# Two norms in rows on ScalarE with a shift from VectorE, and a root and three splits moved in the queues

### Which function is being tuned?

```python
# in the scan layer: g = y * z, y the scan, z the gate
mu, var = jnp.mean(g, -1), jnp.var(g, -1)
ln = (g - mu) / jnp.sqrt(var + LN_EPS) * gamma + beta      # norm 1
...
x = x + ga * scan_layer(h)
h = _layernorm(x, axis=-1) * (1 + cb) + sb                 # norm 2
x = x + gb * two_layers(h)      # qkv projections, local attention, gated FFN
```

### What does the change do?

ScalarE applies norm 2 of sequence 2 and norm 1 of sequence 3, as root * x + shift, with shift = -mean * root from VectorE. The root of norm 1 of sequence 3 comes earlier in ScalarE's list, and `h_hi.2` and `w1_hi.1` later; on GpSimd `h_lo.2` comes after `q_unit0.0`.

```diff
 scalar:
-  v_sb0.0 b_rstd2.2 wq_hi.1 qk_sq0.1 v_sb1.1 qk_sq1.1 b_hB.2 kT1.0 h_hi.2 qT1.0 kT0.0 w1_hi.1 qk_ln.1 qk_r.1
-  qk_r2.1 qT0.0 b_rstd1.3 s_exp1.0 qk_sq0.2 s_exp0.0 kT0.1 qk_sq1.2 qT0.1 qT1.1 pT10.0 qk_ln.2 qk_r.2 qk_r2.2
-  pT11.0 b_hB.3 v_sb0.1 pT01.0
+  v_sb0.0 b_rstd2.2 wq_hi.1 b_xn2.2 qk_sq0.1 v_sb1.1 qk_sq1.1 b_rstd1.3 b_hB.2 kT1.0 qT1.0 kT0.0 h_hi.2 b_xn1.3
+  qk_ln.1 qk_r.1 qk_r2.1 qT0.0 s_exp1.0 qk_sq0.2 s_exp0.0 kT0.1 qk_sq1.2 qT0.1 qT1.1 pT10.0 qk_ln.2 qk_r.2
+  qk_r2.2 pT11.0 b_hB.3 v_sb0.1 w1_hi.1 pT01.0
 vector:
-  b_st1.3 rot_u1.0 rot_w1.0 b_xn2.2 rot1.0 qk_ss0.1 b_ag1.3 rot_u0.1 qk_ss1.1 rot_w0.1 rot_u1.1 rot_w1.1
-  s_max1.0 b_xn1.3 rot1.1
+  b_st1.3 rot_u1.0 b_sh2.2 rot_w1.0 rot1.0 qk_ss0.1 b_ag1.3 rot_u0.1 qk_ss1.1 rot_w0.1 b_sh1.3 rot_u1.1 rot_w1.1
+  s_max1.0 rot1.1
 gpsimd:
-  qk_clip.0 h_lo.1 qk_na.0 rot0.0 qk_nb.0 qk_nc.0 k_unit1.0 q_unit1.0 k_unit0.0 h_lo.2 q_unit0.0 qk_clip.1
+  qk_clip.0 h_lo.1 qk_na.0 rot0.0 qk_nb.0 qk_nc.0 k_unit1.0 q_unit1.0 k_unit0.0 q_unit0.0 h_lo.2 qk_clip.1
...
 the step b_xn on ScalarE:
+            def b_normalised(u, k):
+                r = scan_work(u)["tanh" if k == 1 else "rstd"]
+                act.wait_ge(sig[f"b_sh{k}"], 1)
+                for t in range(TILES):
+                    tok = slice(TILE * t, TILE * t + TILE)
+                    last = f(r[:, tok], seq(f"b_rows{k}", u)[:, tok], ACT.Identity, scale=b_root_row[:, k - 1, u, t:t + 1],
+                             bias=b_shift[:, k - 1, u, t:t + 1])
+                last.then_inc(sig[f"b_xn{k}"], 1)
...
 the step b_sh on VectorE:
+            def b_shifts(u, k):
+                dve.wait_ge(sig[f"b_rstd{k}"], u + 1)
+                v.scalar_tensor_tensor(b_shift[:, k - 1, u, :], b_mv[:, k - 1, u, :, 0], -1.0, b_root_row[:, k - 1, u, :], ALU.mult, ALU.mult)\
+                    .then_inc(sig[f"b_sh{k}"], 1)
```

More of the change, by code:

```diff
@@ L86 @@
         table_exp.0 b_rstd1.2 b_rstd2.1 qk_sq1.0 qk_sq0.0 w1_hi.0 b_hB.1 h_hi.1 b_xs.3 qk_ln.0 qk_r.0 qk_r2.0 v_sb1.0
-        v_sb0.0 b_rstd2.2 wq_hi.1 qk_sq0.1 v_sb1.1 qk_sq1.1 b_hB.2 kT1.0 h_hi.2 qT1.0 kT0.0 w1_hi.1 qk_ln.1 qk_r.1
-        qk_r2.1 qT0.0 b_rstd1.3 s_exp1.0 qk_sq0.2 s_exp0.0 kT0.1 qk_sq1.2 qT0.1 qT1.1 pT10.0 qk_ln.2 qk_r.2 qk_r2.2
-        pT11.0 b_hB.3 v_sb0.1 pT01.0 s_exp0.1 qk_sq0.3 oT0.0 s_exp1.1 qk_sq1.3 qT1.2 kT1.2 pT01.1 qT0.2 pT00.1 pT10.1
-        v_sb0.2 kT0.2 qk_ln.3 qk_r.3 qk_r2.3 pT11.1 v_sb0.3 oT0.1 s_exp0.2 s_exp1.2 table_gelu.0 c_gelu1.0 c_gelu2.0
@@ new lines @@
+        qk_r2.2 pT11.0 b_hB.3 v_sb0.1 w1_hi.1 pT01.0 s_exp0.1 qk_sq0.3 oT0.0 s_exp1.1 qk_sq1.3 qT1.2 kT1.2 pT01.1
+        qT0.2 pT00.1 pT10.1 v_sb0.2 kT0.2 qk_ln.3 qk_r.3 qk_r2.3 pT11.1 v_sb0.3 oT0.1 s_exp0.2 s_exp1.2 table_gelu.0
+        c_gelu1.0 c_gelu2.0 kT1.3 c_gelu0.0 pT01.2 pT00.2 pT11.2 table_exp.0 s_exp0.3 oT0.2 oT1.2 qk_sq1.4 s_exp1.3
+        v_sb1.4 table_gelu.0 c_gelu0.1 c_gelu1.1 c_gelu2.1 c_hi.2 qk_sq0.4 h_hi.5 c_gelu2.2 pT01.3 c_gelu0.2 c_gelu1.2
+        table_exp.0 qk_ln.4 qk_r.4 qk_r2.4 qk_sq0.5 qk_sq1.5 pT10.3 pT11.3 oT0.3 qk_ln.5 oT1.3 qk_r.5 qk_r2.5 qT0.4
@@ new lines @@
+        kT0.4 h_hi.6 kT1.4 qT1.4 v_sb0.4 s_exp0.4 qk_sq0.6 s_exp1.4 v_sb1.5 qk_sq1.6 qT0.5 kT0.5 table_gelu.0
+        c_gelu1.3 c_gelu0.3 kT1.5 c_gelu2.3 table_exp.0 qk_ln.6 qT1.5 pT00.4 qk_r.6 qk_r2.6 s_exp0.5 pT11.4 qk_sq0.7
+        oT0.4 s_exp1.5 qk_sq1.7 pT00.5 qT0.6 v_sb1.6 kT0.6 kT1.6 qk_ln.7 qk_r.7 v_sb0.6 pT10.5 pT11.5 qk_r2.7 pT01.5
+        s_exp0.6 s_exp1.6 v_sb0.7 oT1.5 pT00.6 pT10.6 pT01.6 s_exp0.7 s_exp1.7 c_hi.4 pT00.7 pT11.7 pT10.7
+        table_gelu.0 c_gelu1.4 c_gelu2.4 oT0.7 c_gelu0.4 c_gelu0.5 c_gelu1.5 c_gelu2.5 c_hi.7 c_gelu1.6 c_gelu2.6
@@ L100 @@
+        c_gelu0.6 c_gelu0.7 c_gelu2.7 c_gelu1.7""",
     "vector": """
@@ L104 @@
         b_w.3 b_ag2.1 b1_set.0 b_scan.3 b_xn1.2 b_xn2.1 qk_ss1.0 b_x1.2 qk_ss0.0 rot_u0.0 b_st2.2 rot_w0.0 b_ag2.2
-        b_st1.3 rot_u1.0 rot_w1.0 b_xn2.2 rot1.0 qk_ss0.1 b_ag1.3 rot_u0.1 qk_ss1.1 rot_w0.1 rot_u1.1 rot_w1.1
-        s_max1.0 b_xn1.3 rot1.1 s_max0.0 s_rec1.0 b1_set.1 b_x1.3 qk_ss0.2 rot_u0.2 b_st2.3 rot_w0.2 b_ag2.3 qk_ss1.2
-        s_rec0.0 b_xn2.3 rot_u1.2 rot_w1.2 h_hi.3 kT1.1 s_max0.1 pT00.0 oT1.0 rot0.2 s_max1.1 s_rec0.1 qk_ss0.3
-        rot_u0.3 rot_w0.3 s_rec1.1 x_attn.0 qk_ss1.3 c_st.0 rot_u1.3 c_ag.0 rot_w1.3 v_sb1.2 w1_lo.0 rot1.3 s_max0.2
@@ L109 @@
[L109 to L118, removed]
@@ L119 @@
-        c_lo.5 c_act0.4 c_ag.6 x_attn.7 c_xn.6 c_st.7 c_ag.7 c_hi.6 c_lo.6 x_ffn.4 c_xn.7 c_act1.5 c_act0.5 c_act2.5
-        c_lo.7 o_comp.0 c_act0.6 x_ffn.5 c_act2.6 c_act1.6 o_comp.1 c_act0.7 c_act2.7 c_act1.7 x_ffn.6 o_comp.2
-        x_ffn.7 o_comp.3""",
+        b_st1.3 rot_u1.0 b_sh2.2 rot_w1.0 rot1.0 qk_ss0.1 b_ag1.3 rot_u0.1 qk_ss1.1 rot_w0.1 b_sh1.3 rot_u1.1 rot_w1.1
+        s_max1.0 rot1.1 s_max0.0 s_rec1.0 b1_set.1 b_x1.3 qk_ss0.2 rot_u0.2 b_st2.3 rot_w0.2 b_ag2.3 qk_ss1.2 s_rec0.0
@@ new lines @@
+        b_xn2.3 rot_u1.2 rot_w1.2 h_hi.3 kT1.1 s_max0.1 pT00.0 oT1.0 rot0.2 s_max1.1 s_rec0.1 qk_ss0.3 rot_u0.3
+        rot_w0.3 s_rec1.1 x_attn.0 qk_ss1.3 c_st.0 rot_u1.3 c_ag.0 rot_w1.3 v_sb1.2 w1_lo.0 rot1.3 s_max0.2 oT1.1
+        c_xn.0 s_max1.2 k_unit0.3 s_rec0.2 q_unit1.3 x_attn.1 c_hi.0 c_lo.0 v_sb1.3 s_rec1.2 c_st.1 kT0.3 qT0.3 c_ag.1
+        c_act1.0 qT1.3 c_act0.0 c_act2.0 pT10.2 s_max0.3 c_xn.1 w1_lo.1 x_ffn.0 h_hi.4 h_lo.4 s_max1.3 s_rec0.3 c_hi.1
+        c_lo.1 rot_u1.4 x_attn.2 rot_w1.4 c_st.2 c_ag.2 qk_ss1.4 s_rec1.3 c_xn.2 c_act0.1 c_act1.1 c_act2.1 pT00.3
@@ new lines @@
+        c_lo.2 x_ffn.1 rot_u0.4 qk_ss0.4 rot_w0.4 c_act0.2 c_act2.2 rot0.4 c_act1.2 qk_ss0.5 qk_ss1.5 rot_u0.5 x_ffn.2
+        q_unit1.4 rot_w0.5 rot_u1.5 x_attn.3 rot_w1.5 c_st.3 c_ag.3 s_max0.4 h_lo.6 c_xn.3 s_max1.4 c_hi.3 s_rec0.4
+        c_lo.3 v_sb0.5 rot_u0.6 qk_ss0.6 s_rec1.4 rot_w0.6 rot_u1.6 rot_w1.6 qk_ss1.6 c_act0.3 c_act1.3 c_act2.3
+        s_max0.5 x_ffn.3 h_hi.7 pT01.4 pT10.4 s_rec0.5 s_max1.5 rot_u0.7 rot_w0.7 qk_ss0.7 s_rec1.5 oT1.4 qk_ss1.7
+        rot_u1.7 rot_w1.7 qT1.6 rot1.7 s_max0.6 q_unit1.7 s_max1.6 oT0.5 s_rec0.6 v_sb1.7 kT0.7 x_attn.4 qT1.7 qT0.7
@@ L122 @@
+        s_rec1.6 s_norm1.6 kT1.7 s_max0.7 pT11.6 s_max1.7 c_st.4 c_ag.4 oT1.6 s_rec0.7 oT0.6 c_xn.4 s_rec1.7 x_attn.5
+        s_norm1.7 c_lo.4 c_st.5 pT01.7 c_ag.5 x_attn.6 c_act1.4 c_xn.5 c_act2.4 oT1.7 c_st.6 c_hi.5 c_lo.5 c_act0.4
+        c_ag.6 x_attn.7 c_xn.6 c_st.7 c_ag.7 c_hi.6 c_lo.6 x_ffn.4 c_xn.7 c_act1.5 c_act0.5 c_act2.5 c_lo.7 o_comp.0
+        c_act0.6 x_ffn.5 c_act2.6 c_act1.6 o_comp.1 c_act0.7 c_act2.7 c_act1.7 x_ffn.6 o_comp.2 x_ffn.7 o_comp.3""",
     "gpsimd": """
         consts_set.0 b_rstd0.2 b_rstd0.3 b_g.0 b_rstd1.0 b_xh.0 b_xh.1 b_g.2 wq_lo.0 b_g.3 b_xh.2 rot_set.0 rot_set.1
-        qk_clip.0 h_lo.1 qk_na.0 rot0.0 qk_nb.0 qk_nc.0 k_unit1.0 q_unit1.0 k_unit0.0 h_lo.2 q_unit0.0 qk_clip.1
+        qk_clip.0 h_lo.1 qk_na.0 rot0.0 qk_nb.0 qk_nc.0 k_unit1.0 q_unit1.0 k_unit0.0 q_unit0.0 h_lo.2 qk_clip.1
@@ L213, in build @@
         b_root_row = sb("b_root_row", [128, 2, SEQS, TILES])
+        b_shift = sb("b_shift", [128, 2, SEQS, TILES])
         idf = sb("idf", [128, 128])
@@ L830, in _ @@
                 step[f"b_rstd{k}"] = lambda u, k=k: b_root(u, k)
+                step[f"b_xn{k}"] = lambda u, k=k: b_normalised(u, k)
             for k in range(3):
@@ L1181, in _ @@
                 step[f"b_xn{k}"] = lambda u, k=k: b_normalised(u, k)
+                step[f"b_sh{k}"] = lambda u, k=k: b_shifts(u, k)
             for k in range(3):
```

### What does the profiler show before the change?

One profiled execution on the slowest core, in us unless ns is written; L12 is line 12 of the kernel. 1 busy time (PEld: TensorE's weight loads), 2 busy tenths in 40 slices (PEclk: granted clock), 3 DMA queues, 4 the chain that ended last, 5 costly groups with the idle time before them and its releaser, 6 DMA issues. The chain is left out here.

```text
span 193.6 us, 5644 instructions; the slowest of 8 cores (192.3 to 193.6 us)
## 1 busy us (share of the span) xinstructions
PE 180.3 (93%) x1960; PEld 144.2 (74%) x1960; DVE 168.8 (87%) x343; ACT 150.7 (78%) x461; POOL 123.3 (64%) x149
## 2 busy tenths in 40 slices
PE   7989995997889999999999999899999999999992
PEld 5676673695668778798787886787888888887970
DVE  2488999999999989998799999799599998857895
ACT  4279899878987997998896983999999889581520
POOL 2044949769998999788326678999898830511100
PEclk9999999699999999999999999999999999999999
DMA  4796540200001101120000000211000201000011
GB/s 98 156 305 179 220 160 4 54 5 0 0 3 31 28 2 29 32 54 3 0 2 3 0 3 2 58 26 30 3 0 20 44 19 39 2 3 0 3 54 54
DMA packets 4909, 8.37 MB, mean 43 GB/s; under 512 B 1041, under 2 KB 2706, under 8 KB 4882
## 3 DMA queue, kind: packets, MB, share of 16 engines
q1 hardware_dynamic: 4594, 7.89, 15.1%
q10 hardware_dynamic: 288, 0.13, 0.4%
HBM read 5.40 MB, written 0.52 MB: 31 GB/s over the span
## 5 line engine op out<-in xcount | busy, mean ns | idle before, releaser
L769 ACT ACTIVATE prob<-ps,nmax 128x128 f32<-128x128 f32 x128 | 45.0, 400 | 1.7 <-DVE nmax L1049 1.7
L1320 POOL TENSOR_TENSOR qk_u<-qk_u,rn 128x512 f32<-128x512 f32 x28 | 30.0, 1089 | 2.4 <-DVE qk_u L1092 1.4
L769 ACT ACTIVATION_READ_ACCUMULATOR prob<-ps,nmax 128x1 f32 x128 | 30.9, 241 | 0.0
L1324 POOL TENSOR_TENSOR prob<-prob,lrec 128x1024 f32<-128x1024 f32 x14 | 26.9, 1921 | 5.8 <-DVE lrec L1056 5.8
L1311 POOL TENSOR_TENSOR qk_u<-qk_u,qk_w 128x1024 f32<-128x1024 f32 x10 | 23.8, 2383 | 0.5 <-DVE qk_w L1085 0.5
L1049 DVE TENSOR_REDUCE nmax<-ps 128x8 f32<-128x1024 f32 x16 | 19.4, 1212 | 1.8 <-PE ps L521 1.7
L1036 DVE TENSOR_REDUCE ss<-qk_sq 128x16 f32<-128x1024 f32 x16 | 19.3, 1213 | 1.2 <-ACT qk_sq L705 1.1
L1075 DVE TENSOR_TENSOR qk_u<-ps,rot 128x1024 f32<-128x1024 f32 x16 | 19.4, 1214 | 0.1
L1085 DVE TENSOR_TENSOR qk_w<-ps,rot 128x1024 f32<-128x1024 f32 x16 | 19.3, 1209 | 0.0
L489 PE MATMUL ps<-idf,qk_u 128*128 128x128 f32 x128 | 18.0, 277 | 0.9 <-ACT prob L769 0.8
L705 ACT ACTIVATE qk_sq<-ps 128x1024 f32<-128x1024 f32 x16 | 16.7, 1050 | 2.4 <-PE ps L469 2.4
(11 more groups left out here) (153 smaller groups left out, 506.7 us busy)
## 6 DMA issues: line engine op xcount, KB each, us to landing
V<-V SPq DMA_DIRECT2D x16, 128.0 KB, 2.3
wq<-in_wqkv SPq DMA_DIRECT2D x2, 768.0 KB, 7.4
w1s<-in_w SPq DMA_DIRECT2D x2, 341.0 KB, 12.5
x_row<-in_x SPq DMA_DIRECT2D x4, 128.0 KB, 4.0
X<-in_xT SPq DMA_DIRECT2D x1, 512.0 KB, 6.2
wos<-in_wo SPq DMA_DIRECT2D x1, 512.0 KB, 10.4
outT<-X SPq DMA_DIRECT2D x4, 128.0 KB, 1.8
w2s<-in_w SPq DMA_DIRECT2D x1, 384.0 KB, 10.7
```

What stands on the lines that cost most here:

```text
L769: last = f(prob[:, t, h, :], ps[:, bank_of[f"s_mm{t}", u] + h // 4, o], ACT.Exp, bias=nmax[:, t, h:h + 1], accum_out=lsum[:, t, h:h + 1])
L1320: g.tensor_tensor(x, x, r, ALU.mult).then_inc(sig[f"{'qk'[which]}_unit{t}"], 1)
L1324: g.tensor_tensor(prob[:, t], prob[:, t], lrec[:, t, :].unsqueeze(2).broadcast_to([128, HEADS, 128]), ALU.mult).then_inc(sig[f"s_norm{t}"], 1)
```

### How fast was the old version?

| what | value |
|---|---|
| time, median of 3 runs | 195.57 us (195.05 to 199.53) |
| profiled execution: time, span of the slowest core | 195.39 us, 193.6 us |
| busy: TensorE, VectorE | 180.3 us (93%), 168.8 us (87%) |
| busy: ScalarE, GpSimd | 150.7 us (78%), 123.3 us (64%) |
| TensorE in 36 to 42, 42 to 48, 48 to 54, 54 to 60 us | 6.00, 4.80, 5.17, 5.22 of 6 us busy |
| ScalarE in the same four stretches | 4.63, 4.99, 6.00, 5.39 of 6 us busy |
| TensorE in 66 to 90, 90 to 130, 130 to 174 us | 24.00 of 24, 38.73 of 40, 43.73 of 44 us busy |

### Did it help?

Run time stayed within half a per cent, up by 0.49%.

| | before | after |
|---|---|---|
| median of 20 runs each | 195.72 us | 196.48 us |
| lowest run | 194.68 us | 196.08 us |
| ratio | | 1.0049, 95% interval 1.0027 to 1.0071 |
| span of core 0 in the profiled executions | 193.6 us | 193.5 us |

The kernel became slower by half a per cent; the forecast was 0.2% faster, and its range ended at 196.3 us. The profiled execution after took 199.0 us: on core 7 alone TensorE's granted clock fell to 0.58 in 24 to 30 us, ahead of the changed steps, and its span is 197.2 us; so I read core 0, as before.

A forecast was written before the change was run, and what follows sets the result against it. No engine alone bounds 36 to 60 us; ScalarE's queue before the first exponentials counts. ScalarE and TensorE save 0.2 to 0.6 us, GpSimd gives back 0 to 0.3, about 0.3 off: 195.2 us, between 194.3 and 196.3.

The forecast's parts named there:

- What moves before 66 us arrives at the end nearly unchanged: TensorE, practically always busy from 66 us on: what its earlier gaps shrink or grow by should reach the end nearly unchanged.
- VectorE's gain mostly turns into waiting: VectorE, 48 to 54 us: wins 1.2 us (1.46 removed, two 0.1 us shifts added), mostly spent waiting for ScalarE's exponentials.
- Each pair of norms costs ScalarE 0.7 us: ScalarE: four added 128x128 activations out of PSUM, about 0.36 us each, so 0.7 us at each of two places.
- Ahead of the key copy ScalarE comes out about even: ScalarE's queue before the key copy TensorE waits for: gains the root, loses the split of h, about even.
- Between the key copy and the first exponentials ScalarE needs 0.2 us less, and this is what counts: ScalarE there: loses weights' split 0.86 and root 0.49 us, gains split of h 0.42 and norm 0.7: 0.2 us less.
- The weights' split costs nothing near 61 us: ScalarE near 61 us: the moved weights' split lands beside a 0.8 us wait and costs nothing.
- GpSimd is up to 0.6 us late, which gives back only 0 to 0.3 of the saving: GpSimd's h_lo.2 waits until about 45.4 us; rotation sum and norms move up to 0.6 us, giving back 0 to 0.3.
- The strongest way to the other side: GpSimd's 0.6 us delay fully reaches sequence 1's tile 0 key transposes and scores: 196.2 us; no chance given.

### Why was the prediction wrong?

The main cause: ScalarE's split of h of sequence 2 was moved behind the key copy of tile 0 in ScalarE's list, and GpSimd, whose next step needs it, stood still for 1.78 us instead of 0.94. GpSimd was 1.31 us late at the step behind, the clip of the square sums of sequence 1. It is 5.69 of 6 us busy in each of the next two stretches of six us, so it carried the lateness to the places where VectorE and ScalarE wait for it, and the end came 1.5 us later on the core compared.

I measure from the last instruction ahead of the change, VectorE's cosine product of tile 1 of sequence 0, to the end; medians of the eight cores are 156.4 us before the change and 157.8 after. With the split alone put back ahead of the query copy this fell to 156.8 us; the kernel took 196.20 us, ratio to the kernel before 1.0037 (0.9994 to 1.0079), and TensorE's clock fell a second time on two cores of the profiled execution. With the first shift (of norm 2 of sequence 2) alone moved behind the sine product, so that it took 0.15 instead of 0.98 us, the time from the cosine product to the end stayed at 157.75 us and the kernel took 196.47 us, ratio 1.0068 (1.0023 to 1.0112). With both it was 156.6 us, and the kernel took 195.14 us, ratio 0.9972 (0.9933 to 1.0011). The last two kernels differ in the place of the split alone. So the place of the split is worth 1.2 us from the cosine product to the end. The late split alone, put into the kernel before, cost 0.9 us there with TensorE's clock at full speed.

- "What moves before 66 us arrives at the end nearly unchanged": right. 1.51 us late at VectorE's last norm in rows, 1.49 us at the end.
- "VectorE's gain mostly turns into waiting": right, and more than mostly. Ahead of the sine product of tile 1 VectorE even had more work than before, since the first shift took 0.98 us instead of the 0.1 I gave it. The second took 0.15.
- "Each pair of norms costs ScalarE 0.7 us": 0.81 and 0.79 us.
- "Ahead of the key copy ScalarE comes out about even": wrong. The key copy of tile 0 began 0.48 us later, counted from the cosine product.
- "Between the key copy and the first exponentials ScalarE needs 0.2 us less, and this is what counts": right in size, 3.08 us before and 2.89 after, but it isn't what counted: the first exponential still began 0.29 us later. My sum then took 0.2 to 0.6 us for it, although its terms give 0.2 and nothing stands behind the rest.
- "The weights' split costs nothing near 61 us": right. It ran from 60.91 to 61.77 us, and the copy behind it began 0.69 us after the start of the transposes that it copies, against 0.70 before.
- "GpSimd is up to 0.6 us late, which gives back only 0 to 0.3 of the saving": this is the step that failed. GpSimd was 1.31 us late at the clip of sequence 1. I had its step start at 45.4 us, 9.99 us after the cosine product; with its 0.73 us that alone puts the clip 0.8 us late, not 0.6. And it started at 10.48. On ScalarE the root, now ahead of the key copy of tile 1, made that copy 0.47 us late. The norm further ahead cost 0.45 us too, but a wait for TensorE behind it fell from 1.02 to 0.58 us and took that up. Then the query copy ahead of the split waited 0.75 us for TensorE, 0.30 before. I discounted the delay because VectorE would disturb GpSimd less, and it didn't: beside VectorE's rotation sum one small GpSimd step took 1.24 in place of 0.25 us, another 0.30 in place of 1.16, and by the root GpSimd's lateness had gone from 1.31 to 1.44 us. Its busy time of 5.69 of 6 us in 48 to 54 us and 5.75 in 54 to 60 stood in the stages before; it had hardly any slack, and I had its delay shrink on the way.
- The strongest way to the other side, GpSimd's delay reaching the key transposes of tile 0 of sequence 1 in full, was this mechanism, sized at half: 0.6 us and 196.2 us, where the median was 196.48. TensorE did wait 0.46 us there, its transposes 1.15 us late; the full 1.5 us arrived at the last root and the clip of sequence 2, for which VectorE and ScalarE waited 1.06 and 1.11 us.

The time shows only 0.76 us between the medians, and 1.40 between the lowest runs. Two readings fit this; neither has a run of its own. First, the kernel before has more runs with a further fall of the clock. Of its 31 runs beside the experiments, 11 have their slowest core at a mean clock of 0.974 to 0.983 and take 196.09 to 197.34 us, and the other 20 take 194.27 to 195.83. Of the 20 runs of the changed kernel two have it there, at 196.86 and 199.0 us, and the others take 196.08 to 196.89. Without those runs the medians are 195.0 and 196.5 us, though the two sets were not run side by side. Second, a dip of TensorE's clock between 32 and 38 us costs the two kernels unequally. The time from the cosine product to the end, in us, with the one core or more that each kernel has at full clock from there on:

| kernel | cores at full clock | cores with the dip |
|---|---|---|
| before | 155.67 (one) | 156.33 to 156.84 |
| changed | 157.82 to 157.85 (three) | 157.81 to 158.20 |
| changed, first shift later | 157.58 and 157.67 (two) | 157.59 to 158.11 |
| changed, split put back | 156.58 (one) | 156.55 to 156.87 |
| changed, split put back, first shift later | 156.29 and 156.40 (two) | 156.45 to 156.82 |
| before, with the late split alone | 156.53 to 156.61 (four) | 157.26 to 157.59 |

The dip costs 0.7 to 1.2 us before, and 0.7 to 1.1 with the late split alone, but at most 0.5 where ScalarE has the norms. So it isn't GpSimd's lateness that hides it. ScalarE's key copy of tile 1 shows it: in the kernel before it begins 6.15 us after the cosine product at full clock and 7.06 to 7.47 with the dip, in the changed one 7.54 and 7.52 to 7.85. At full clock the change thus costs 2.2 us. The place of the split accounts for 0.9 to 1.3 of that, and 0.6 to 0.7 remain with the split and the first shift both put right, where the key copy still begins 1.2 us late. Which of the other moved steps costs them was not tested, and the figure rests on one core of the kernel before.

The Trainium skill, "SBUF — State Buffer", section "SBUF: two separate sides", says that VectorE and GpSimd hold one pair of ports exclusively: a VectorE operation with two inputs in SBUF and a GpSimd operation that reads SBUF exclude each other for a whole instruction. The traces agree: the first shift (both inputs in SBUF) took 0.98 us and ended 0.02 us after GpSimd's sum, and 0.15 us when it came after that sum, while the cosine product, with one input in PSUM, took 1.21 us beside the same sum.

### What carries over to other kernels?

When a step moves back in one engine's list, find who reads it first, and look whether that engine has idle time afterwards: a queue that is nearly full for the next ten us passes the delay on, whatever its share of the whole span (64% here). A tiny helper operation can last as long as the instruction of the other engine beside it (0.98 us against 0.15 here); place it behind that long instruction, not beside it. And compare executions from a mark just ahead of the change, core by core: here the start moved by a microsecond and more between cores and runs, as much as the effect, and a dip of the clock hid part of it.

### What did the hardware show that I had not expected?

A VectorE instruction on two elements per partition took 0.96 to 1.00 us on every core, in the changed kernel and in the two variants that left it there, beside GpSimd's 2.4 us sum, and 0.14 to 0.17 us behind it. Removing this stall of 0.8 us changed the end by 0.08 us while the split of h was late, and by 0.25 us with it put back (medians of the cores). The second shift, 0.15 us in the changed kernel, took 0.15 to 0.64 us in the two kernels with the split put back, where it can meet GpSimd's low part of h (0.56 us, ending at 44.45 with that step's 44.43, on one core).

TensorE's granted clock went to 0.50, the lower of its two levels (1.2 GHz), for about 3.5 us between 32 and 38 us, on seven cores of the kernel before and five of the changed one. In the changed kernel with the split of h put back ahead of the query copy it did so a second time on two of eight cores (0.73 over 42 to 48 us on one), and there the time from the cosine product to the end was 1.0 and 1.6 us longer than the median of all; with the first shift moved as well, no core of the profiled execution showed it. What decides about the second fall stays open.
